# Edge counts of a graph layer: two full-array products per edge tile become four products in the 64-column halves

## The chip, the cores and the metric

One NeuronCore of a Trainium2 chip runs the whole program. The metric is device time in microseconds (us) of one execution; the kernel before takes 750.56 us (median of 3 runs, 750.54 to 751.99).

## The reference, cut to what matters

A graph of 1250 nodes and 21250 edges (10000 random pairs in both directions and one self loop per node) goes through two residual layers. The first layer computes for each edge, from the features of its source node and from its own attributes, a message of 14 blocks of 128 values, and sums the messages by destination. The second layer is two graph convolutions with the normalised adjacency matrix and a three-layer decoder:

```
W   = (shifted_softplus(f_ij @ Wf1 + bf1) @ Wf2 + bf2) * rcut_ij      # per edge
agg = segment_sum(messages(x[idx_j], direction) * W, idx_i)           # first layer
deg = zeros(n).at[d].add(1.0);  norm = deg**-0.5 [s] * deg**-0.5 [d]  # second layer
out = segment_sum((x @ W.T)[s] * norm, d)                             # twice
```

The second layer needs, for each pair of nodes, how many edges join them. The kernel makes this table of counts in the same pass over the edges in which it makes the sums of the first layer.

## The kernel before, in words

A prologue (about the first 110 us) normalises the nodes, sorts the edges into 20 blocks of 64 nodes and writes two tables to DRAM: one record per edge and one row per node. A node's row has 512 features and 640 bf16 numbers, a one-hot row. An epilogue (from about 624 us) does the rest of both layers.

Between them lies the edge loop (`edge_loop`, L699 to L1121): 186 tiles of 128 edges, three to a step (`GT`), four steps to a turn of the hardware loop. GpSimd gathers records and node rows by indirect DMA. ScalarE makes the softplus and the scaled one-hot matrices `shot`. VectorE makes the one-hot matrices `hot` and `khot` and multiplies the filter values with the features (`products`, L948), which gives `prod`. TensorE runs, for tile t, in this order (`step`, L1069):

- `filter_` (L1034): four products of 512 columns (L1035, L1037, L1038, L1039) that make the filter of tile t+1 in one of two PSUM banks `psW`, on the full array of 128 columns.
- In the first tile of a step `turn` (L1026), a transpose; in the last tile of a step `z` (L1031), three fp32 products. The second tile of a step has neither.
- `sums` (L1051): eight fp32 products that add the edges' messages to `psA`. Four (`low`) use 64 columns of stationary data and write partitions 0 to 63, four (`high`) write partitions 64 to 127; they are issued alternately, so they stand in the two column halves of the array. An fp32 product stands in the trace as two weight loads and two MATMUL records, so a tile has 16 records here. The helper `add` (L1049) issues them.
- `counts` (L1064): two bf16 products on the full array with `khot` (128 edges by 128 columns) as stationary data and the node row's one-hot part as moving data, 512 columns into bank 0 of `psN` and 128 columns into bank 1. Both are issued at L1049 too. The second increments the semaphore `summed`.

So the order on TensorE is filter, (turn or z), sums, counts, filter, and so on. The waits are written by hand. `filter_` waits until the product step of the tile before is done (`prod_done`, L1078), in the last tile of a step also for the hidden layer (`hu_ready`, `hr_ready`, L1076). `sums` waits for its own tile's `prod_done` (L1093) and for `flushed` (L1095). `counts` waits for `counts_flushed` (L1097). Where a block of 64 nodes ends (about every ninth tile, 20 times in all), ScalarE's `empty` (L848) waits on `summed`, copies `psA` to `AGG` (L852), clears it (L854) and increments `flushed`; VectorE's `empty` (L956) does the same with `psN` (L960, L961, L964, L965) and `counts_flushed`. VectorE's `products` also waits on `summed`, for the counts of two tiles before.

Of the kernel before, what the change touches and what calls it, by code (L numbers as in the profile page):

```python
# [37 lines left out]
SW = 64  # L38
SB = NPAD // SW
HALF = NPAD // 2  # L40
# [6 lines left out]
D = 512  # L47
# [651 lines left out]
def edge_loop(nc, k):  # L699
# [4 lines left out]
    with ExitStack() as ctx:  # L704
        def sb(name, shape, dt):
            return ctx.enter_context(nc.sbuf_tensor("loop_" + name, shape, dt))

        def ps(name, shape, dt=F32):
            return ctx.enter_context(nc.psum_tensor("loop_" + name, shape, dt))

        def sem(name):
            return ctx.enter_context(nc.semaphore("loop_" + name))
# [13 lines left out]
        khot = sb("khot", [P, 2, GT, P], BF16)  # L726
# [9 lines left out]
        psN = ps("psN", [P, 2, D])  # L736
# [21 lines left out]
        summed = sem("summed")  # L758
# [265 lines left out]
        def _(pe):  # L1024
# [23 lines left out]
            def add(dst, left, right):  # L1048
                return pe.matmul(dst, left, right, start=False, stop=False, skip_group_check=True)  # L1049
# [13 lines left out]

            def counts(p, q, j):  # L1064
                dhot = node[:, q, j, D:ROW].bitcast(BF16)
                add(psN[:, 0, :], khot[:, p, j, :], dhot[:, 0:D])
                add(psN[:, 1, 0:HALF - D], khot[:, p, j, :], dhot[:, D:HALF]).then_inc(summed, 1)

            def step(i, q, prepare=True, turned=True):  # L1069
                s, p = RING * i + q, q % 2  # L1070
                for j in range(GT):
                    u = GT * q + j
                    t = UN * i + u
                    ahead = prepare or j < GT - 1
                    if j == GT - 1 and prepare:
                        pe.wait_ge(hu_ready, s + 2)  # L1076
                        pe.wait_ge(hr_ready, s + 2)
                    pe.wait_ge(prod_done, t + 1)  # L1078
                    if ahead:
                        filter_(p if j < GT - 1 else 1 - p, (j + 1) % GT, (u + 1) % 2)  # L1080
                    if j == 0 and prepare and turned:
                        pe.wait_ge(rec_in[(q + 2) % RING], landed(i, q + 2))
                        pe.wait_ge(fT_ready, s + 2)
                        turn((q + 2) % RING)
                        pe.wait_ge(keys_ready, s + 1)
                        pe.wait_ge(shot_ready, s + 1)
                    elif j == 0:
                        pe.wait_ge(keys_ready, s + 1)
                        pe.wait_ge(shot_ready, s + 1)
                    if j == GT - 1 and prepare and turned:  # L1090
                        pe.wait_ge(fT_ready, s + 3)
                        z()
                    pe.wait_ge(prod_done, t + 2)  # L1093

                    pe.wait_ge(flushed[u % 2], UN // 2 * i + u // 2 + 1)  # L1095
                    sums(p, j, u % 2)
                    pe.wait_ge(counts_flushed[u % 2], UN // 2 * i + u // 2 + 1)  # L1097
                    counts(p, q, j)
# [555 lines left out]
```

## Time and profile before

| | before |
|---|---|
| time, median of 3 runs | 750.56 us |
| the profiled execution's own time | 749.81 us |
| its span in the trace | 747.9 us |
| TensorE (PE) busy | 669.8 us, 90% |
| PE weight loads (PEld) busy | 494.8 us, 66% |
| VectorE (DVE) busy | 590.7 us, 79% |
| ScalarE (ACT) busy | 500.5 us, 67% |
| GpSimd (POOL) busy | 438.1 us, 59% |
| mean granted TensorE clock | 0.979 |

The end of a MATMUL record is modelled: records of one engine overlap, so a record's length is not what the product costs. The distance from one start to the next is what a product costs, and the prediction reads starts. The timeline rounds them to 0.01 us. In a merged row ("x12") the start is that of the first record.

### The profile page before, as it was taken

The numbers are of one execution on the slowest core, as the hardware profiler recorded it, in microseconds if no ns is written. First come the engines' busy times: TensorE is split into PE (matmuls) and PEld (weight loads), VectorE is DVE, ScalarE is ACT, GpSimd is POOL, SyncE is SP. The second block draws the span as 40 slices with busy tenths as digits, with TensorE's granted clock in tenths as the row PEclk, the third lists the DMA queues.
The fourth block names the chain that finished last, engine by engine and source line by source line (L and its number), as shares of the span: only waits on it lengthen the run. The fifth ranks groups of instructions, "written<-read, shape, count | busy, mean of one in ns | idle before, by whom it ended". The sixth has DMA issues, their size and how long they took to land. (4 is left out here: it accounts for less than half of the span.)

```text
span 747.9 us, 19652 instructions
## 1 busy us (share of the span) xinstructions
PE 669.8 (90%) x5602; PEld 494.8 (66%) x5602; DVE 590.7 (79%) x1680; ACT 500.5 (67%) x1427; POOL 438.1 (59%) x485
## 2 busy tenths in 40 slices
PE   0487648999999999999999999999999998989898
PEld 0486635767777777777777667777767777876543
DVE  9999727888888889888888888888888883857213
ACT  0599627778877887787788778788878864443240
POOL 5193467777767777677777667766777735600000
PEclk9999968999999999999999999999999999989999
DMA  7543025556446545545555554555555875763003
GB/s 217 190 177 138 24 78 175 183 151 193 154 143 193 160 144 166 185 146 153 167 176 148 164 176 152 158 164 172 147 169 173 146 81 171 144 121 56 0 1 137
DMA packets 34604, 108.25 MB, mean 145 GB/s; under 512 B 7933, under 2 KB 14448, under 8 KB 34328
## 3 DMA queue, kind: packets, MB, share of 16 engines
q0 software_dynamic: 21024, 82.40, 38.3%
q1 hardware_dynamic: 12882, 25.10, 11.8%
q10 hardware_dynamic: 672, 0.43, 0.2%
q8 instruction: 13, 0.21, 0.1%
q14 instruction: 13, 0.11, 0.0%
HBM read 91.81 MB, written 9.54 MB: 136 GB/s over the span
## 5 line engine op out<-in xcount | busy, mean ns | idle before, releaser
L775 POOL DMA_INDIRECT loop_rec<-rec_dram,loop_stage x192 | 190.2, 990 | 95.9 <-issue 51.8
L1049 PE MATMUL loop_psA<-loop_prod,loop_shot 128*64 128x128 f32 x2604 | 205.2, 278 | 12.3 <-ACT loop_psA L854 6.2
L837 ACT ACTIVATE loop_shot<-loop_hot,loop_rec 128x64 f32<-128x64 f32 x744 | 197.0, 337 | 24.9 <-DVE loop_hot L913 24.5
L781 POOL DMA_INDIRECT loop_node<-node_dram,loop_rec x186 | 179.9, 967 | 56.7 <-issue 49.3
L1049 PEld LDWEIGHTS loop_psA<-loop_prod,loop_shot 128*64 128x64 f32 x2604 | 160.5, 138 | 63.5 <-issue 47.1
L941 DVE SCALAR_TENSOR_TENSOR loop_along<-loop_node,loop_rec,loop_along 128x128 f32<-128x128 f32 x372 | 103.1, 345 | 31.0 <-ACT loop_along L844 31.0
L954 DVE TENSOR_TENSOR loop_prod<-loop_psW,loop_node 128x384 f32<-128x384 f32 x186 | 101.6, 546 | 0.0
L950 DVE TENSOR_TENSOR loop_prod<-loop_psW,loop_node 128x256 f32<-128x256 f32 x186 | 78.0, 419 | 17.6 <-PE loop_psW L1039 10.7
L1035 PE MATMUL loop_psW<-bias,ones 128*128 128x512 f32 x186 | 89.5, 481 | 2.2 <-DVE loop_hr L932 1.9
L1049 PE MATMUL loop_psN<-loop_node,loop_khot 128*128 128x512 bf16 x372 | 83.1, 305 | 0.0
L1049 PE MATMUL loop_psA<-loop_prod,loop_hot 128*64 128x128 f32 x372 | 81.0, 299 | 0.0
L1038 PE MATMUL loop_psW<-w2r,loop_hu 128*128 128x512 f32 x186 | 74.2, 399 | 0.0
L1037 PE MATMUL loop_psW<-w2u,loop_hu 128*128 128x512 f32 x186 | 74.0, 398 | 0.0
L1039 PE MATMUL loop_psW<-w2u,loop_hr 128*128 128x512 f32 x186 | 73.6, 396 | 0.0
L844 ACT ACTIVATE loop_along<-loop_node,loop_rec 128x128 f32<-128x128 f32 x186 | 60.4, 390 | 4.5 <-DMA loop_node<-node_dram,loop_rec 4.5
L1031 PEld LDWEIGHTS loop_psZ<-loop_fT,wf 96*128 96x128 f32 x372 | 52.3, 195 | 6.1 <-ACT loop_fT L817 0.7
L1031 PE MATMUL loop_psZ<-loop_fT,wf 96*128 96x128 f32 x372 | 53.0, 279 | 0.4 <-ACT loop_fT L817 0.4
L1035 PEld LDWEIGHTS loop_psW<-bias,ones 128*128 128x128 f32 x186 | 35.7, 192 | 25.9 <-issue 3.6
L951 DVE TENSOR_TENSOR loop_prod<-loop_psW,loop_along 128x128 f32<-128x128 f32 x186 | 52.0, 279 | 0.0
L918 DVE TENSOR_SCALAR loop_khot<-iotah,loop_rec 128x128 bf16<-128x128 f16 x186 | 51.3, 307 | 0.0
L831 ACT CAST loop_hu<-loop_hsum 128x384 fp32r<-128x384 f32 x62 | 31.5, 509 | 29.5 <-DVE loop_hsum L927 29.5
L932 DVE TENSOR_TENSOR loop_hr<-loop_hsum,loop_hu 128x384 fp32r<-128x384 f32 x62 | 35.1, 566 | 13.3 <-ACT loop_hu L831 12.1
(253 smaller groups left out, 1119.5 us busy)
## 6 DMA issues: line engine op xcount, KB each, us to landing
end_swap<-AT SPq DMA_DIRECT2D x2, 1600.0 KB, 16.2
AT<-end_swap SPq DMA_DIRECT2D x2, 1600.0 KB, 16.2
loop_rec<-rec_dram,loop_stage POOLq DMA_INDIRECT x192
loop_node<-node_dram,loop_rec POOLq DMA_INDIRECT x186
rec_dram<-sort_REC SPq DMA_DIRECT2D x1, 2656.2 KB
node_dram<-sort_X SPq DMA_DIRECT2D x10, 256.0 KB, 2.9
sort_X<-in_x_dram SPq DMA_DIRECT2D x1, 2304.0 KB
end_X<-in_x_dram SPq DMA_DIRECT2D x1, 2304.0 KB
```

What stands on the lines that cost most here:

```text
L775: pool.indirect_dma_start(out=rec[:, q, j, :], out_offset=None, in_=rec_dram, in_offset=bass.IndirectOffsetOnAxis(ap=stage[:, q, j:j + 1], ...
L781: pool.indirect_dma_start(out=node[:, q, j, :], out_offset=None, in_=node_dram, in_offset=bass.IndirectOffsetOnAxis(ap=rec[:, q, j, DST:DS ...
L837: last = act.activation(shot[:, p, j, c, :], hot[:, p, j, :], ACT.Copy, scale=rec[:, q, j, CO + c:CO + c + 1])
L941: last = dve.scalar_tensor_tensor(out=along[:, p, j, :], in0=node[:, q, j, C * (1 + i):C * (2 + i)], scalar=rec[:, q, j, CO + 1 + i:CO + 2 ...
L950: dve.tensor_tensor(prod[:, r, 0:2, :], psW[:, r, 0:2 * C].rearrange("p (k f) -> p k f", k=2), xs, ALU.mult)
L954: dve.tensor_tensor(prod[:, r, 3:6, :], wd, xv, ALU.mult).then_inc(prod_done, 1)
L1031: last = pe.matmul(psZ[:, P * j:P * (j + 1)], wf1[:, j, :], fT[:, :], start=True, stop=True)
L1035: pe.matmul(psW[:, r, :], ones3[:, :], bias3[:, :], start=True, stop=False)
L1037: pe.matmul(psW[:, r, :], hu[:, p, cols], w2u[:, :], start=False, stop=False)
L1038: pe.matmul(psW[:, r, :], hu[:, p, cols], w2r[:, :], start=False, stop=False)
L1039: pe.matmul(psW[:, r, :], hr[:, p, cols], w2u[:, :], start=False, stop=True).then_inc(w_ready, 1)
L1049: return pe.matmul(dst, left, right, start=False, stop=False, skip_group_check=True)
```

## The change

`counts` issues four products instead of two. The stationary matrix `khot` is cut in its left and right 64 columns, each product writes 64 partitions of `psN`, and the two products of 128 columns (bank 1) are issued ahead of the two of 512 columns (bank 0). The values that arrive in `psN` are the same; `summed` is incremented by the last of the four.

```
             def counts(p, q, j):
                 dhot = node[:, q, j, D:ROW].bitcast(BF16)
-                add(psN[:, 0, :], khot[:, p, j, :], dhot[:, 0:D])
-                add(psN[:, 1, 0:HALF - D], khot[:, p, j, :], dhot[:, D:HALF]).then_inc(summed, 1)
+                for c, (bank, w) in enumerate(((1, HALF - D), (0, D))):
+                    for h in range(2):
+                        half = slice(SW * h, SW * h + SW)
+                        last = add(psN[half, bank, 0:w], khot[:, p, j, half], dhot[:, D - D * c:D - D * c + w])
+                last.then_inc(summed, 1)
```

## Rows read from the trace of the kernel before

**Rows 1.** The page: busy time by engine, and the granted clock in 40 slices.

```profile
PE 669.8 (90%) x5602; PEld 494.8 (66%) x5602; DVE 590.7 (79%) x1680; ACT 500.5 (67%) x1427; POOL 438.1 (59%) x485
PEclk9999968999999999999999999999999999989999
```

**Rows 2.** One stretch in the middle of the edge loop, busy us by engine.

```profile
300.00:400.00 100.00, 97.98 (x899) 71.87 (x897) 88.47 (x286) 79.58 (x256) 72.18 (x74) 1.00 0.54 166
```

**Rows 3.** TensorE's timeline (start us, length us, engine, line, operation, count).

```profile
300.09 0.39 PE L1038 MATMUL loop_psW<-w2r,loop_hu 128*128 128x512 f32 x1
300.32 0.39 PE L1039 MATMUL loop_psW<-w2u,loop_hr 128*128 128x512 f32 x1
300.64 0.32 PE L1049 MATMUL loop_psA<-loop_prod,loop_shot 128*64 128x128 f32 x1
300.80 0.27 PE L1049 MATMUL loop_psA<-loop_prod,loop_shot 128*64 128x128 f32 x1
300.91 0.83 PE L1049 MATMUL loop_psA<-loop_prod,loop_shot 128*64 128x128 f32 x12
301.67 0.45 PE L1049 MATMUL loop_psN<-loop_node,loop_khot 128*128 128x512 bf16 x2
301.92 0.48 PE L1035 MATMUL loop_psW<-bias,ones 128*128 128x512 f32 x1
302.23 0.40 PE L1037 MATMUL loop_psW<-w2u,loop_hu 128*128 128x512 f32 x1
...
304.98 0.48 PE L1035 MATMUL loop_psW<-bias,ones 128*128 128x512 f32 x1
...
307.48 0.47 PE L1035 MATMUL loop_psW<-bias,ones 128*128 128x512 f32 x1
...
309.86 0.48 PE L1035 MATMUL loop_psW<-bias,ones 128*128 128x512 f32 x1
```

**Rows 4.** Records of rows 3 apart, by narrow windows: last sums pair, short counts product.

```profile
301.45 0.28 PE L1049 MATMUL loop_psA<-loop_prod,loop_shot 128*64 128x128 f32 x2
301.89 0.22 PE L1049 MATMUL loop_psN<-loop_node,loop_khot 128*128 128x128 bf16 x1
```

**Rows 5.** The weight loads of the same tile (PEld), with the idle time before them.

```profile
300.64 0.13 PEld L1049 LDWEIGHTS loop_psA<-loop_prod,loop_shot 128*64 128x64 f32 x1 [0.36 <-issue]
300.69 0.14 PEld L1049 LDWEIGHTS loop_psA<-loop_prod,loop_shot 128*64 128x64 f32 x1
301.66 0.11 PEld L1049 LDWEIGHTS loop_psN<-loop_node,loop_khot 128*128 128x128 bf16 x2 [0.17 <-issue]
301.89 0.19 PEld L1035 LDWEIGHTS loop_psW<-bias,ones 128*128 128x128 f32 x1
302.00 0.19 PEld L1037 LDWEIGHTS loop_psW<-w2u,loop_hu 128*128 128x128 f32 x1
```

**Rows 6.** Waits from 120 to 610 us (total us, times, longest).

```profile
PEld loop_psN L1049 <- issue: 30.4, 177, 0.2
PE loop_psA L1049 <- ACT loop_psA L854: 6.2, 18, 0.4
PEld loop_psW L1035 <- issue: 3.3, 13, 0.4
```

**Rows 7.** Timeline around one block's end, three engines.

```profile
533.95 0.22 PE L1049 MATMUL loop_psN<-loop_node,loop_khot 128*128 128x128 bf16 x1
534.30 0.59 ACT L852 COPY AGG<-loop_psA 128x512 f32 x1 [1.98 <-PE loop_psN L1049]
534.92 0.59 ACT L854 COPY loop_psA<-loop_zerof 128x512 f32<-128x512 f32 x1
535.65 0.29 PE L1049 MATMUL loop_psA<-loop_prod,loop_shot 128*64 128x128 f32 x1 [0.38 <-ACT loop_psA L854]
535.98 0.17 DVE L965 MEMSET loop_psN<- 128x128 f32 x1
```

**Rows 8.** The instructions of line 852, and the loop's first L1035 product.

```profile
L852 ACT COPY AGG<-loop_psA x20: 569/587/589, 141.7 to 621.1; 128x512 f32 x20
110.51 0.77 PE L1035 MATMUL loop_psW<-bias,ones 128*128 128x512 f32 x1
L1035 PE MATMUL loop_psW<-bias,ones x186: 467/476/775, 107.5 to 617.0; 128*128 128x512 f32 x186
```

## The prediction

> **What bounds the kernel now.** I read the page first, then the stretch table of the loop, then TensorE's timeline start by start, then the waits. By the page TensorE is busiest, 669.8 of 747.9 us, at a granted clock near full [rows 1]. In the middle of the edge loop it is busy 97.98 of 100 us, VectorE 88.47, ScalarE 79.58, GpSimd 72.18 [rows 2]. Modelled ends make such a busy time weak evidence, so look at the starts. Three tiles, one of each kind, go from 301.92 (L1035) over 304.98 and 307.48 to 309.86: 7.94 us [rows 3]. At that rate 185 tiles take 185/3 x 7.94 = 489.6 us; the loop took 617.0 - 110.5 = 506.5 us [rows 8]. So all waits in the loop together are worth some 17 us, and most of it hangs on the 20 ends of blocks [rows 6 to 8]. In nearly all other tiles TensorE goes through its own work without a pause that another engine ends. What the change does to TensorE's own sequence therefore counts nearly in full.
>
> **The sequence before, at the place of the change.** From the last pair of sums to the second filter product: 301.45 (last pair), 301.67 (512-column counts product), 301.89 (128-column counts product), 301.92 (L1035), 302.23 (L1037): 0.78 us [rows 3, 4]. What this is made of:
> - A pair of fp32 records in the two halves costs 0.11 us (300.80 to 300.91) [rows 3], both halves together; after the last pair the counts begin only 0.22 later. 
> - Between counts and filter there is no such hole. The load of L1035 starts with the short counts product at 301.89, the next load follows at 302.00 [rows 4, 5]: this fp32 load of 128 columns takes 0.11 and covers the short product, which alone needs some 0.05. From that second load to L1037's start are 0.23.
>
> **The sequence after, part by part.**
> - *Sums to counts*: the counts now use the same two halves, so the change of mode goes, and the loads run under the last pair. The short pair starts 0.11 after it: 301.56.
> - *Short pair to long pair*: 128 bf16 columns take about 0.05 (a quarter of the 0.21 to 0.22 of 512) if the halves overlap, as the fp32 pairs do. Beneath it the loads for the long pair must pass. Two `khot` loads of 128 columns stand together in 0.11 us [rows 5]; a 64-column fp32 load needs 0.05 (300.64 to 300.69) [rows 5]. I take 0.055: the long pair starts at 301.615, its second half under 0.01 later.
> - *Long pair to filter*: here the mode changes now, for the first time. As in 300.32 to 300.64 I take 0.315 from the second product's start to the load of L1035: 301.935. Nothing covers this load, 0.11: 302.045; and 0.23 to L1037: 302.275.
>
> Against 302.23 that is 0.045 us later per tile. The starts are rounded, so 0.03 to 0.07 are the ends of it. So the change doesn't remove a change of mode; it moves one from before the counts to behind them, where a slow load stands after it which had the short product as cover. The short-first order does put the long product where the load could hide, but a load is not issued across a change of mode in either direction that the trace shows. The four more instructions (two loads, two products) per tile cost nothing further, I think: sixteen loads and sixteen products of the sums pass in under 0.9 us, four per 0.11 [rows 3]. Issued that slowly and bare they would cost 0.11 a tile, the upper end.
>
> The Trainium skill speaks of both points. "TensorEngine Tiling (Array Packing)", Key Properties, says that a change of the tiling mode, not of the tile, drains TensorE: by it the third kind of change pays as the other two do, and the 0.10 are the drain. The same page, Restrictions, says that column tiling switches off the fast weight load. The trace is in line with that, as the two full `khot` loads together span no more than 0.11; by the rule the faster load of the counts is lost, which is why I don't take less than 0.05 for the short pair.
>
> **Who waits for the counts.** `summed` comes with the last product. Before, ScalarE's copy starts 0.35 after the short product's start (533.95 to 534.30) [rows 7]. That product streams for 0.05; the new last one starts 0.27 earlier in the tile (301.62 against 301.89) but streams for 0.21, so `summed` comes 0.27 - 0.16, about 0.10 us, earlier. At the 20 block ends the chain is counts, copy of 0.59, clearing of 0.59, next sums (1.70 us from 533.95 to 535.65), and TensorE waits in it [rows 6, 7]. There the change behind the counts lies within a wait: the 0.045 is not paid, and 0.10 is won. VectorE's clearing ends at 536.15, half a microsecond before that tile's counts are due (sums start plus a tile's eight pairs), so the new first product waits for nothing more. Behind each block end ScalarE and VectorE catch up, and TensorE waits once more or is near it (13 waits ahead of L1035 alone, 3.3 us) [rows 6]. The delays between the block's end and that wait are swallowed; I take two transitions per block.
>
> The sum: 185 transitions from counts to filter, less 20 at block ends, 165 x 0.045 = +7.4; 20 x 0.10 = -2.0; 20 x 2 x 0.045 = -1.8. That is +3.6 us. GpSimd, VectorE and ScalarE have 10 to 28% of slack in the loop [rows 2], their work is unchanged, and the epilogue moves as a whole. Against the profiled execution's 749.81 this gives 753.4 us; the median of the runs stands 0.75 above that, so 754.2 us. With 0.03 and 0.07 a tile the same sum is +1.8 and +6.8: 752.3 to 757.4.
>
> **The rivals.**
> - *The load hides, the change of mode costs less or nothing* (10%). If the load of L1035 is issued beneath the long pair and only the drain stays, L1035 starts at 301.62 + 0.21 + 0.10 = 301.93 and L1037 0.23 later, 302.16: 0.07 less than before. 165 x -0.07 - 2.0 = -13.5 us, 737 us. If the drain goes too it is -0.17 a tile and 720 us. For it: full array to full array (301.89) the load is issued at once [rows 5]. Against it: both existing changes show the hole.
> - *About even* (13%). The cost per tile is 0.01 to 0.03 because this change drains a little sooner (0.08 for 0.10) or because the loads of the short pair's successors are quicker. 165 x 0.02 - 2.0 - 0.8 = +0.5 us, 751.1 us.
> - *The halves don't overlap in bf16* (4%). Then 640 columns pass twice, 0.27 more per tile, and `summed` comes later than before: 165 x 0.315 + 20 x 0.17 - 40 x 0.1 = +51 us, 802 us. The fp32 pairs speak against it: two records in 0.11 each [rows 3].
> - *The drain ahead of the counts stays* (5%), because it belongs to the step from fp32 to bf16 and not to the halves, or the four added instructions are bare. Then 0.145 a tile, +20 us, 771 us. Against it: from bf16 counts to the fp32 filter there is no hole [rows 4, 5].
>
> **How the numbers follow.** My forecast has 68%: 754.2 us. The first two rivals reach to the fast side, the last two far to the slow side. The range 747 to 758 holds the forecast with its bounds and the even case, and leaves out 19%. A change under 0.2% (1.5 us) can't be told from none here. Faster: 0.10 and a small part of the even case, 0.13. Same: the rest of the even case and the forecast's lowest edge, 0.12. Slower: 0.75.
>
> **What would show it.** In the changed kernel's timeline the short pair should start 0.11 behind the last sums pair with no hole in the loads; the long pair 0.05 to 0.06 later; then a hole in the loads ahead of L1035 of about 0.2 to 0.3, in some 165 tiles, and L1035 to L1037 still 0.31. Three tiles should take 8.08 us instead of 7.94, and the copy at L852 should start 0.10 sooner behind the last sums pair. A load of L1035 that begins right with the long product would prove me wrong and make the kernel faster; a step from short to long pair of 0.1 or more would mean that the halves take turns.

## The result and the profile after

The changed kernel takes 752.11 us (median of 20 runs, 750.71 to 754.15) against 749.90 us for the kernel before in the same series (20 runs): a ratio of 1.0027, with a 95% interval of 1.0016 to 1.0038. By the ratio it is slower by 2.0 us, 1.2 to 2.8 by the interval; the two medians are 2.2 us apart. I had forecast a rise of 3.6 us, to a ratio of 1.0049. The sign and the mechanism came out; the size did not.

| | before | after |
|---|---|---|
| span of the profiled execution | 747.9 us | 750.6 us |
| PE busy, records | 669.8 us, 5602 | 675.0 us, 5974 |
| PEld busy | 494.8 us | 508.8 us |
| first and last L1035 product | 107.5, 617.0 us | 108.8, 620.4 us |
| from last sums pair of tile 2 to that of tile 184 | 494.6 us | 496.8 us |

The spans differ by 2.7 us, of which 1.3 us lie ahead of the loop. The first five profiles below (`e0` to `e4`) are of kernels that don't differ ahead of the loop, and its first filter product starts in them anywhere from 106.4 to 109.0 us. One of them, `e1_long_first`, has the changed kernel's loop time and a span of 749.4 us. So this 1.3 is chance of single executions. The loop itself grew by 2.2 us. (The last row of the table is taken from unrounded starts in the trace.)

The page and the stretch table of the changed kernel, which answer to [rows 1, 2]:

```profile
PE 675.0 (90%) x5974; PEld 508.8 (68%) x5974; DVE 590.3 (79%) x1680; ACT 501.2 (67%) x1427; POOL 439.0 (58%) x485
300.00:400.00 100.00, 98.66 (x971) 74.39 (x970) 88.71 (x286) 78.74 (x252) 72.14 (x74) 1.00 0.53 164
```

TensorE is still what bounds the loop; the others' busy time hardly moved. TensorE's timeline, with narrow windows for the last sums pair and the two pairs of counts (answers to [rows 3, 4]), and then its weight loads (answer to [rows 5]):

```profile
300.91 0.28 PE L1049 MATMUL loop_psA<-loop_prod,loop_shot 128*64 128x128 f32 x2
301.01 0.23 PE L1049 MATMUL loop_psN<-loop_node,loop_khot 128*64 128x128 bf16 x2
301.07 0.39 PE L1049 MATMUL loop_psN<-loop_node,loop_khot 128*64 128x512 bf16 x2
301.39 0.50 PE L1035 MATMUL loop_psW<-bias,ones 128*128 128x512 f32 x1
301.73 0.39 PE L1037 MATMUL loop_psW<-w2u,loop_hu 128*128 128x512 f32 x1
...
303.81 0.50 PE L1035 MATMUL loop_psW<-bias,ones 128*128 128x512 f32 x1
306.89 0.50 PE L1035 MATMUL loop_psW<-bias,ones 128*128 128x512 f32 x1
309.43 0.50 PE L1035 MATMUL loop_psW<-bias,ones 128*128 128x512 f32 x1
...
300.91 0.23 PEld L1049 LDWEIGHTS loop_psN<-loop_node,loop_khot 128*64 128x64 bf16 x4
301.38 0.19 PEld L1035 LDWEIGHTS loop_psW<-bias,ones 128*128 128x128 f32 x1 [0.25 <-DVE loop_prod L954]
301.49 0.19 PEld L1037 LDWEIGHTS loop_psW<-w2u,loop_hu 128*128 128x128 f32 x1
```

See how each step of the forecast stands there. The short pair starts 0.10 to 0.11 behind the last sums pair, and its loads begin with that pair (300.91): the hole ahead of the counts is gone. The long pair starts 0.06 later, so the halves do overlap in bf16. Then 0.31 to 0.32 pass before the load of L1035, with a hole of 0.25 in the loads, and only 0.11 later the next load follows; the load of L1035 has nothing beside it. From the last sums pair to L1037 it is 301.73 - 300.91 = 0.82 us against 0.78 [rows 3, 4]. Three tiles take 309.43 - 301.39 = 8.04 us instead of 7.94 [rows 3].

The bracket names VectorE's `prod` as what ended the idle time. That is a label of inference: in other tiles the same hole of 0.25 is put down to "issue", and from the second product of the long pair to the load of L1035 it is 0.307 to 0.309 us in 178 of 184 tiles, whichever name stands there and however long before it `prod` was done. The waits of the changed kernel show both names, 137 + 41 = 178 tiles, where before the hole of 177 tiles stood ahead of the `khot` loads [rows 6]:

```profile
PEld loop_psW L1035 <- issue: 34.9, 137, 0.4
PEld loop_psW L1035 <- DVE loop_prod L954: 10.3, 41, 0.3
PE loop_psA L1049 <- ACT loop_psA L854: 3.7, 18, 0.2
```

The last of these lines was 6.2 us before [rows 6]: at the block ends TensorE waits 0.14 us less. The timeline of one block end shows why (answer to [rows 7]):

```profile
536.54 0.44 PE L1049 MATMUL loop_psN<-loop_node,loop_khot 128*64 128x128 bf16 x4
537.11 0.59 ACT L852 COPY AGG<-loop_psA 128x512 f32 x1 [1.95 <-PE loop_psN L1049]
537.73 0.59 ACT L854 COPY loop_psA<-loop_zerof 128x512 f32<-128x512 f32 x1
538.47 0.29 PE L1049 MATMUL loop_psA<-loop_prod,loop_shot 128*64 128x128 f32 x1 [0.24 <-ACT loop_psA L854]
```

The counts begin 0.11 behind the last sums pair, so that pair is at 536.43; the next sums start 2.04 us later. At 18 block ends TensorE waits like this inside the loop (18 waits in the lines above, and 18 in [rows 6]); there the median of this distance went from 2.139 to 2.032 us, and ScalarE's copy starts 0.680 behind the pair instead of 0.785. The other two of the 20 are different. At one (its copy starts at 408.25 us before) `z` follows and fills the time, so TensorE doesn't wait for the copy; the last lies behind the last tile.

### The profile page after: what moved, and what is told of

It reads as the page before. It is cut to its first block and busy times, and to the rows that moved or that the text cites. A ratio compares the mean times of both kernels' runs of the same rounds, so it can differ in the third digit from the quotient of the medians.

```text
span 750.6 us, 20396 instructions
## 1 busy us (share of the span) xinstructions
PE 675.0 (90%) x5974; PEld 508.8 (68%) x5974; DVE 590.3 (79%) x1680; ACT 501.2 (67%) x1427; POOL 439.0 (58%) x485
## 5 line engine op out<-in xcount | busy, mean ns | idle before, releaser
L1035 PE MATMUL loop_psW<-bias,ones 128*128 128x512 f32 x186 | 93.3, 501 | 2.1 <-DVE loop_hr L932 1.9
L1049 PE MATMUL loop_psN<-loop_node,loop_khot 128*64 128x128 bf16 x744 | 82.8, 300 | 0.0
L1038 PE MATMUL loop_psW<-w2r,loop_hu 128*128 128x512 f32 x186 | 74.1, 398 | 0.0
L1037 PE MATMUL loop_psW<-w2u,loop_hu 128*128 128x512 f32 x186 | 74.0, 398 | 0.0
L1039 PE MATMUL loop_psW<-w2u,loop_hr 128*128 128x512 f32 x186 | 73.5, 395 | 0.0
L1035 PEld LDWEIGHTS loop_psW<-bias,ones 128*128 128x128 f32 x186 | 34.9, 188 | 49.1 <-issue 36.1
```

The source lines that it names most:

```text
L1035: pe.matmul(psW[:, r, :], ones3[:, :], bias3[:, :], start=True, stop=False)
L1037: pe.matmul(psW[:, r, :], hu[:, p, cols], w2u[:, :], start=False, stop=False)
L1038: pe.matmul(psW[:, r, :], hu[:, p, cols], w2r[:, :], start=False, stop=False)
L1039: pe.matmul(psW[:, r, :], hr[:, p, cols], w2u[:, :], start=False, stop=True).then_inc(w_ready, 1)
```

## The experiments

In every experiment "before" is the kernel before on the same chip, run in the same series.

**The changed kernel again** (`e0_after`), the measure for the three that follow. The steps in this expectation were read from the changed kernel's first profile; new in it is whether they come back.

> The changed kernel again, as the measure for the three beside it. Theory A (a change of mode moved behind the counts, the filter's first load bare): from the last sums pair to L1037 0.82 us instead of 0.78, 0.037 more per tile, the copy of psA 0.10 sooner at the 20 block ends; 165 x 0.037 - 2.0 - 2.0 = +2.1 us over the kernel before, about 752. Rival B (the kernel is not slower in the loop; the 2 us are prologue and chance): within 0.5 us of the kernel before.

752.57 us, ratio to before 1.0023 (1.0006 to 1.004); the loop again 2.3 us longer than before, the same steps to 0.001 us. Rival B falls: the loss is in the loop and comes back.

**Long pair first** (`e1_long_first`).

```
-for c, (bank, w) in enumerate(((1, HALF - D), (0, D))):
+for bank, at, w in ((0, 0, D), (1, D, HALF - D)):
```

> The changed kernel with the pair of 512 columns ahead of the pair of 128. Theory A: across a change of mode no load is issued whatever stands last, so the order inside the halves is worth nothing: long pair at 0.11 behind the last sums pair, short pair 0.22 later, load of L1035 0.15 after that, 0.82 us in all as in the changed kernel; 752, within 1 us of it. Rival C (the load of L1035 does begin in part beneath the long pair, so that short first saves something): 0.02 to 0.05 us more per tile, 3 to 8 us slower than the changed kernel, 755 to 760.

751.62 us, ratio 1.0014 (0.9996 to 1.0031), 0.95 us from the changed kernel and inside both intervals. The timeline:

```profile
301.88 0.28 PE L1049 MATMUL loop_psA<-loop_prod,loop_shot 128*64 128x128 f32 x2
301.99 0.39 PE L1049 MATMUL loop_psN<-loop_node,loop_khot 128*64 128x512 bf16 x2
302.20 0.23 PE L1049 MATMUL loop_psN<-loop_node,loop_khot 128*64 128x128 bf16 x2
302.36 0.50 PE L1035 MATMUL loop_psW<-bias,ones 128*128 128x512 f32 x1
302.69 0.39 PE L1037 MATMUL loop_psW<-w2u,loop_hu 128*128 128x512 f32 x1
```

From the last sums pair to L1037 it is 0.81 to 0.82 here too, and the whole loop is within 0.1 us of the changed kernel's.
**Full array, short product first** (`e2_full_short_first`): only the order of the two products of the kernel before.

```
-add(psN[:, 0, :], khot[:, p, j, :], dhot[:, 0:D])
-add(psN[:, 1, 0:HALF - D], khot[:, p, j, :], dhot[:, D:HALF]).then_inc(summed, 1)
+add(psN[:, 1, 0:HALF - D], khot[:, p, j, :], dhot[:, D:HALF])
+add(psN[:, 0, :], khot[:, p, j, :], dhot[:, 0:D]).then_inc(summed, 1)
```

> Two products on the full array as before, but the one of 128 columns first. Theory A: the change of mode stays ahead of the counts, the two khot loads are fast, and the load of L1035 (0.11) now passes under the product of 512 columns (0.21) instead of beside the one of 128 (0.05): from the last sums pair to L1037 0.73 us instead of 0.78, -0.05 per tile; 165 x -0.05 + 2.0 for what VectorE and ScalarE don't let through behind block ends = -6 us, 744. Rival D (the filter's first product is late for another reason than its load, such as the wait on prod_done): same time as before, 750.

745.02 us, ratio 0.9927 (0.9902 to 0.9952): faster than both kernels. The timeline of products and the loads:

```profile
300.16 0.28 PE L1049 MATMUL loop_psA<-loop_prod,loop_shot 128*64 128x128 f32 x2
300.38 0.45 PE L1049 MATMUL loop_psN<-loop_node,loop_khot 128*128 128x128 bf16 x2
300.44 0.38 PE L1049 MATMUL loop_psN<-loop_node,loop_khot 128*128 128x512 bf16 x1
300.89 0.40 PE L1037 MATMUL loop_psW<-w2u,loop_hu 128*128 128x512 f32 x1
...
300.37 0.11 PEld L1049 LDWEIGHTS loop_psN<-loop_node,loop_khot 128*128 128x128 bf16 x2 [0.17 <-issue]
300.44 0.19 PEld L1035 LDWEIGHTS loop_psW<-bias,ones 128*128 128x128 f32 x1
```

The load of L1035 begins with the 512-column product, at 300.44, and passes under it. Last sums pair to L1037: 0.73 us, as expected. The hole of 0.17 ahead of the counts is back. Rival D falls: the load was what the filter waited for.

**Short product in the halves, long one on the full array** (`e4_short_halves_long_full`): half of the change.

```
+for h in range(2):
+    half = slice(SW * h, SW * h + SW)
+    add(psN[half, 1, 0:HALF - D], khot[:, p, j, half], dhot[:, D:HALF])
+add(psN[:, 0, :], khot[:, p, j, :], dhot[:, 0:D]).then_inc(summed, 1)
```

> Half of the change: the product of 128 columns as a pair in the halves, the one of 512 columns on the full array behind it. Theory A: one change of mode between the two, 0.10 as everywhere, and then a load that passes under the long product: last sums pair to L1037 0.73 us, -0.05 per tile against before, -6 us, 744, equal to the full-array kernel with the short product first. Rival D as there: 750. Rival E (what costs is the halves themselves in bf16, not the place of the change of mode): slower than before, about 751 to 752.

744.59 us, ratio 0.9926 (0.9904 to 0.9948), the same as the kernel above it.

```profile
302.11 0.28 PE L1049 MATMUL loop_psA<-loop_prod,loop_shot 128*64 128x128 f32 x2
302.22 0.23 PE L1049 MATMUL loop_psN<-loop_node,loop_khot 128*64 128x128 bf16 x2
302.84 0.39 PE L1037 MATMUL loop_psW<-w2u,loop_hu 128*128 128x512 f32 x1
...
302.38 0.10 PEld L1049 LDWEIGHTS loop_psN<-loop_node,loop_khot 128*128 128x128 bf16 x1
302.38 0.20 PEld L1035 LDWEIGHTS loop_psW<-bias,ones 128*128 128x128 f32 x1
```

Half of what the change does is in this kernel, and it gains 5.5 us. So the halves in bf16 are no loss (rival E falls), and where the mode changes is no matter in itself. What decides is which load stands behind the change of mode: `khot`'s fast one, with a 512-column product for the filter's load to hide under, or the filter's own.

**Four changes of mode per tile** (`e3_long_full_short_halves`).

```
+add(psN[:, 0, :], khot[:, p, j, :], dhot[:, 0:D])
+for h in range(2):
+    half = slice(SW * h, SW * h + SW)
+    last = add(psN[half, 1, 0:HALF - D], khot[:, p, j, half], dhot[:, D:HALF])
```

> The 512-column product on the full array, then the 128-column pair in the halves, so that TensorE changes mode four times per tile instead of twice. Theory A (each change costs about 0.10, and the load behind it is bare: 0.055 for 64 columns, 0.11 for L1035): last sums pair to L1037 1.08 us instead of 0.78, +0.30 on some 145 tiles, and summed 0.145 later at 20 block ends: +46 us over the kernel before, 797. Rival G (a change of mode costs only where fp32 products stand before or behind it, and bf16 to bf16 is free): +0.10 to 0.15 per tile, 765 to 772.

789.89 us, ratio 1.0514 (1.0477 to 1.055), +38.7 us; last sums pair to L1037 1.045 us instead of the 1.08 expected. Its loads show three holes, one at each change:

```profile
300.32 0.10 PEld L1049 LDWEIGHTS loop_psN<-loop_node,loop_khot 128*128 128x128 bf16 x1 [0.17 <-issue]
300.64 0.11 PEld L1049 LDWEIGHTS loop_psN<-loop_node,loop_khot 128*64 128x64 bf16 x2 [0.23 <-issue]
300.82 0.19 PEld L1035 LDWEIGHTS loop_psW<-bias,ones 128*128 128x128 f32 x1
300.93 0.19 PEld L1037 LDWEIGHTS loop_psW<-w2u,loop_hu 128*128 128x128 f32 x1
```

From the first to the second load it is 0.32, a 512-column stream and 0.10: bf16 to bf16 pays as well, and rival G falls. From the second to the third it is 0.18 where a 64-column load, 128 columns of stream and 0.10 would be 0.21. That is the missing 0.03, and it is the load. With the long pair first, where the loads of the short pair lie under the long one, stream and 0.10 together took 0.147 from the second short product to the load of L1035; here they take 0.172. So the bare load of the halves adds some 0.02 to 0.03 us, not 0.055.

**A product of zeros ahead of L1035, one row** (`e5_after_bf16_zeros_first`), in the changed kernel.

```
+pe.matmul(psW[:, r, :], zrow[:, 0:P], zrow[:, :], start=True, stop=False)
-pe.matmul(psW[:, r, :], ones3[:, :], bias3[:, :], start=True, stop=False)
+pe.matmul(psW[:, r, :], ones3[:, :], bias3[:, :], start=False, stop=False)
```

> The changed kernel with one more product at the head of each filter: 512 bf16 columns of zeros on the full array, with a fast load, so that the load of L1035 (0.11) has something to pass under again. Theory A (behind the moved change of mode the 0.11 of this load are bare, beside a drain of 0.10): the added product costs its 0.22 less the 0.11 that it hides, some 0.12 per tile on the 145 or so tiles that pay, +18 us over the changed kernel, 770. Rival F (the changed kernel pays the drain alone, the load is not bare): the full 0.22 to 0.23, +33 us, 785.

801.14 us, ratio 1.0653 (1.0616 to 1.0689): slower than both theories allowed. In this kernel L1035 is the product of zeros and L1036 the one with the biases:

```profile
301.42 0.09 PEld L1035 LDWEIGHTS loop_psW<-loop_zrow 1*128 1x128 bf16 x1 [0.25 <-DVE loop_prod L954]
301.74 0.19 PEld L1036 LDWEIGHTS loop_psW<-bias,ones 128*128 128x128 f32 x1 [0.23 <-issue]
301.85 0.19 PEld L1038 LDWEIGHTS loop_psW<-w2u,loop_hu 128*128 128x128 f32 x1
```

There is a second hole, of 0.23, between the one-row load and the next. The experiment added a change of mode of its own and tells nothing about the load; it was made again.

**The same with 128 rows** (`e6_after_zeros_128_rows`), `zrow` made 128 partitions high.

> The product of zeros again, with 128 rows of stationary data instead of one, so that it changes no mode itself (the one-row product left a hole of its own behind it, 0.32 us from its start to the load of L1035). Theory A: last sums pair to L1037 0.94 instead of 0.82 us, +0.12 per tile, because the 0.11 of the load of L1035 pass under the product: about +18 us over the changed kernel, 770. Rival F (this load is not bare in the changed kernel): 1.04, +0.22 per tile, 785 or more.

768.75 us, ratio 1.023 (1.0207 to 1.0253), near the 770 of theory A and far from the 785 of rival F.

```profile
301.62 0.10 PEld L1035 LDWEIGHTS loop_psW<-loop_zrow 128*128 128x128 bf16 x1 [0.25 <-issue]
301.62 0.20 PEld L1036 LDWEIGHTS loop_psW<-bias,ones 128*128 128x128 f32 x1
301.85 0.19 PEld L1038 LDWEIGHTS loop_psW<-w2u,loop_hu 128*128 128x128 f32 x1
```

The second hole is gone, the load of the biases starts with the product of zeros. Last sums pair to L1038, which here is the product that is L1037 in the changed kernel: 0.942 us, +0.124.

**The control** (`e7_full_short_first_zeros`): the same product in the full-array kernel with the short product first.

> The control: the same product of zeros in the kernel with both counts products on the full array, short first, where by theory A the load of L1035 is hidden already. Theory A: there it costs its full 0.22 per tile, last sums pair to L1037 0.94 instead of 0.73, the same as with the halves plus zeros; some +30 us over that kernel's 745, 775. Rival F: it costs the same in both kernels.

770.95 us, ratio 1.0265 (1.0245 to 1.0284), +25.9 us over that kernel's 745.02 where 30 were expected. Its loads:

```profile
301.45 0.11 PEld L1050 LDWEIGHTS loop_psN<-loop_node,loop_khot 128*128 128x128 bf16 x2 [0.17 <-issue]
301.55 0.10 PEld L1035 LDWEIGHTS loop_psW<-loop_zrow 128*128 128x128 bf16 x1
301.74 0.19 PEld L1036 LDWEIGHTS loop_psW<-bias,ones 128*128 128x128 f32 x1
301.96 0.19 PEld L1038 LDWEIGHTS loop_psW<-w2u,loop_hu 128*128 128x128 f32 x1
```

No hole stands ahead of the filter here, and each of the filter's loads passes under a product. Last sums pair to the product behind the biases: 0.940 us, +0.216. So one and the same product costs 0.124 us in the changed kernel and 0.216 in the other. The difference, 0.09, is the load that it hides in the one and that was hidden before in the other. It is a little under the 0.11 of that load because in the changed kernel the product of zeros brings a bare load of its own, a fast one: two such `khot` loads start 0.015 us apart in the kernel before. Rival F falls.

The steps of all kernels side by side, from the last sums pair to the second real filter product, as means over the quiet tiles without `turn` and `z`, from unrounded starts. The times are medians of each kernel's own series, in which the kernel before took 749.9 (first two rows), 751.1 (next three), 751.2 (long full, short halves; zeros of one row) and 750.7 us (the last two):

| kernel | us | time |
|---|---|---|
| before | 0.781 | 749.9 |
| changed | 0.819 | 752.1 |
| halves, long pair first | 0.819 | 751.6 |
| full array, short first | 0.724 | 745.0 |
| short halves, long full | 0.725 | 744.6 |
| long full, short halves | 1.045 | 789.9 |
| changed, zeros of one row | 1.133 | 801.1 |
| changed, zeros of 128 rows | 0.943 | 768.8 |
| full array, short first, zeros | 0.940 | 771.0 |

## Why the prediction was wrong in size and right in kind

- *What bounds the loop*: right in the main. Every step that grew or shrank on TensorE moved the loop the same way, but not in full. With the short product first on the full array the step is 0.055 shorter, which would be 10.0 us on 182 tiles, and the loop became 5.0 us shorter (494.6 to 489.6, measured as in the table of the result). In the three tiles behind each block end nothing of it arrives: those 57 tiles together took 0.3 us more than before, not 3.1 less. With four changes of mode the step is 0.264 longer, 48 us, and the loop grew by 39.6.
- *Sums to counts, 0.11; short to long pair, 0.055*: right, 0.109 and 0.056 measured (mean of the quiet tiles).
- *Long pair to filter, 0.315 from the second product's start, then 0.11 bare*: the mechanism was right, and this is the mis-sized term. Measured it is 0.307 from the second product's start; 0.315 is right from the first one's. I read the 0.32 of the other direction [rows 3] and set it behind the wrong start. Together with rows rounded to 0.01 us, of which I put 0.78 for what is 0.781 to 0.783 before, it made 0.045 of 0.037. Over 165 transitions that is 7.4 instead of 6.1 us.
- *Block ends, 20 x 0.10 won*: the size is right, the number is a little high. The distance fell by 0.106 us at each of the 18 block ends where TensorE waits inside the loop, 1.90 us in sum. At the nineteenth it doesn't wait, and the twentieth lies behind the loop.
- *Two transitions swallowed per block*: right in kind, too low. In the three tiles behind each of the 19 block ends in the loop (57 tiles) it grew by 0.14 us, where 57 times 0.037 would be 2.1: 2.0 us swallowed, nearly three transitions a block, against 1.5 for two of 0.037. The other 107 tiles compared grew by 0.037 each, 3.94 us. The sum 3.94 + 0.14 - 1.90 = 2.2 us is the loop's growth.
- *VectorE's clearing hides*: nearly. In the changed kernel as before three waits of `psN` loads end with L965, 0.8 against 0.7 us in all.
- *The rivals*: the even case put 0.01 to 0.03 on a tile; measured are 0.037, between it and my 0.045, and the forecast's own lower bound of 0.03 held. So the step that failed is the one from the long pair to the filter: the term of 0.045 a tile was read too high by a fifth, in a sum whose other terms take half of it away again. Term by term, the forecast 7.4 - 2.0 - 1.8 = 3.6 became 6.1 - 1.9 - 2.0 = 2.2: of the 1.4 us too much, 1.3 are this term. The stated base of 750.56 us was also 0.7 us above the median of the longer series, which moved the absolute forecast, not the difference.

What the prediction saw and did not follow up is that its own reason contained a faster kernel. If a fast load belongs behind the change of mode and the slow one under a long product, the short product goes first on the full array. That is one swapped pair of lines, and it gives 745.0 us.

## What to carry to other kernels

Moving work into the array's halves doesn't remove a change of mode when the next product needs the full array; count the changes around the loop, and then look at the weight load that stands right behind each. Put the fast load behind the change and a long product ahead of the slow load. In a forecast from differences of 0.01 us that is multiplied by 165, read each step from its own pair of starts, and give the rounding its share of the range before other terms are taken off.

## What the runs showed of the hardware

- Between products on the full array and products in the 64-column halves no weight load is issued until about 0.10 us after the last column (0.307 less a stream of 0.213 behind the long pair, 0.147 less 0.053 behind the short one), in either direction and for fp32 and bf16 alike. "TensorEngine Tiling (Array Packing)" of the Trainium skill, Key Properties, says a mode change drains the engine; the traces agree and put the price at 0.09 to 0.11 us, plus the load that is then bare: 0.11 us for 128 fp32 columns, some 0.02 for the bf16 halves and 0.015 for 128 bf16 columns.
- A product with one row of stationary data ahead of one with 128 rows pays the same hole (0.32 from load to load behind a 512-column stream), and the hole is gone with 128 rows. `z` with 96 rows and `turn` with 96 columns don't pay it: in the kernel before their first load is issued 0.003 us after the start of L1039, the filter's last product, and they start 0.23 us behind it, as one filter product does behind the other.
- An fp32 load of 128 columns takes 0.11 us and is free under 512 bf16 columns; under 128 columns half of it shows.
